# Feed-forward network: gate and softmax one group ahead, first layer's products parted two and two, weights prepared inside the pipeline's block

### What does this kernel compute?

```python
# xf: tokens after a layer norm, (n, 128); fc1_w, fc2_w (4, 128, 128); lora_A (4, 128, 16); lora_B (4, 16, 128)
gate_logits = jax.nn.softmax(xf @ gate_w.T, axis=-1)
thresholds = jax.nn.sigmoid(xf @ thr_w.T) * (1.0 / e)
adapted = gate_logits - thresholds
selected = (adapted >= 0).astype(xf.dtype)
weights = adapted * selected
wsum = jnp.sum(weights, axis=-1, keepdims=True)
wsum = jnp.where(wsum == 0, jnp.ones_like(wsum), wsum)
weights = weights / wsum
hidden = jax.nn.relu(jnp.einsum('ni,ehi->neh', xf, fc1_w))
lo = jnp.einsum('neh,ehr->ner', hidden, lora_A)
lo = jnp.einsum('ner,ero->neo', lo, lora_B)
expert_out = jnp.einsum('neo,edo->ned', lo, fc2_w)
out = jnp.einsum('ne,ned->nd', weights, expert_out)
```

### Which lines change?

The block that prepares the weights is dissolved. Its transpositions and copies stand at the head of the pipeline's block, the transposed matrices land in the two output banks (po), the zeroing goes to GpSimd, and the product M is made after the first group's last products. Gate, logits, softmax and weighing of group g + 1 stand in the turn of group g. TensorE's turn becomes: products 0 and 1 of g, transposition of g + 1, output of g - 1, gate of g + 1, products 2 and 3 of g, the weights' transposition of g, the rank products of g.

```diff
--- before.py
+++ after.py
@@ -1775,37 +1775,14 @@
         pt, pl, pg, pw = m.ps(), m.ps(), m.ps((P, 4, P)), m.ps()
         pf = [m.ps() for e in range(2)]
         po = [m.ps((P, 4, D)) for u in range(2)]
-        s_t, s_tc, s_dve = m.sem("t"), m.sem("tc"), m.sem("dve")
+        s_dve = m.sem("dve")
         (s_xn, s_turned, s_xT, s_fc1, s_hid, s_low, s_lowc, s_gate, s_gatec, s_exp, s_weight, s_wide, s_wT, s_wl, s_o, s_y, s_dve2) = (m.sem(n) for n in (
             "xn", "turned", "xT", "fc1", "hid", "low", "lowc", "gate", "gatec", "exp", "weight", "wide", "wT", "wl", "o", "y", "dve2"))
         s_store = two("store")
         G = NT // 4
         out_v = out.rearrange("b (t p) d -> p (b t) d", p=P)
-        with nc.Block() as block:
-            @block.tensor
-            def _(pe):
-                R_ = FEXP * LORA
-                for e in range(FEXP):
-                    nc.tensor.transpose(pt[:, P * e:P * e + P], raw[:, e, :], k["ident"][:, :])
-                nc.tensor.transpose(pl[:, 0:R_], raw[0:R_, 4, :], k["ident"][0:R_, 0:R_])
-                nc.tensor.transpose(pl[:, P:P + FEXP + 1], raw[0:FEXP + 1, 5, :], k["ident"][0:FEXP + 1, 0:FEXP + 1]).then_inc(s_t, 1)
-                pe.wait_ge(s_tc, 7)
-                for e in range(FEXP):
-                    ins = nc.tensor.matmul(pw[SLOT * e:SLOT * e + SLOT, 0:D], BT[:, e, :], fc2T[:, e, :], start=True, stop=True, skip_group_check=True)
-                ins.then_inc(s_t, 1)
-
-            @block.vector
-            def _(dve):
-                for t in (A[:, :, :], BT[:, :, :], gw[:, :]):
-                    nc.vector.memset(t, 0.0).then_inc(s_tc, 1)
-                dve.wait_ge(s_tc, 3)
-                dve.wait_ge(s_t, 1)
-                nc.vector.tensor_copy(A[:, :, 0:LORA], Ar[:, :, :]).then_inc(s_tc, 1)
-                nc.vector.tensor_copy(fc2T[:, :, :].rearrange("p a b -> p (a b)"), pt[:, :]).then_inc(s_tc, 1)
-                nc.vector.tensor_copy(BT[:, :, 0:LORA], pl[:, 0:FEXP * LORA].rearrange("p (e r) -> p e r", e=FEXP)).then_inc(s_tc, 1)
-                nc.vector.tensor_copy(gw[:, 0:FEXP + 1], pl[:, P:P + FEXP + 1]).then_inc(s_tc, 1)
-                dve.wait_ge(s_t, 2)
-                nc.vector.tensor_copy(M[:, :], pw[:, 0:D])
+        raw_t, fc2_t = po[0], po[1]
+        s_zero, s_raw, s_prep, s_M, s_Mc = (m.sem(n) for n in ("zero", "raw", "prep", "M", "Mc"))
         with nc.Block() as block:
             @block.vector
             def _(dve):
@@ -1855,25 +1832,42 @@
                     after(dve, s_store[u], 8 * (g - u))
                     nc.vector.tensor_tensor(yo[u][:, :, :], H[:, bass.ds(g * 4, 4), :], po[u][:, :, :], ALU.add).then_inc(s_y, 1)
 
+                def keep_gates():
+                    dve.wait_ge(s_zero, 3)
+                    dve.wait_ge(s_raw, 1)
+                    nc.vector.tensor_copy(gw[:, 0:FEXP + 1], raw_t[:, 1, 0:FEXP + 1]).then_inc(s_prep, 1)
+                    nc.vector.tensor_copy(A[:, :, 0:LORA], Ar[:, :, :]).then_inc(s_prep, 1)
+
+                def keep_rest():
+                    nc.vector.tensor_copy(BT[:, :, 0:LORA], raw_t[:, 0, 0:FEXP * LORA].rearrange("p (e r) -> p e r", e=FEXP)).then_inc(s_prep, 1)
+                    dve.wait_ge(s_raw, 2)
+                    nc.vector.tensor_copy(fc2T[:, :, :], fc2_t[:, :, :]).then_inc(s_prep, 1)
+
                 normalise(0, 0)
+                keep_gates()
+                normalise(1, 1)
+                keep_rest()
+                logits(0, 0)
+                weigh(0, 0)
                 for g, u, first, last, lead in pairs(dve, G):
-                    if not first:
-                        logits(g - 1, 1 - u)
+                    if first:
+                        dve.wait_ge(s_M, 1)
+                        nc.vector.tensor_copy(M[:, :], pw[:, 0:D]).then_inc(s_Mc, 1)
+                    else:
+                        add(g - 1, 1 - u)
                     if not last:
-                        normalise(g + 1, 1 - u)
-                    if not lead:
-                        add(g - 2, u)
-                    if not first:
-                        weigh(g - 1, 1 - u)
-                        product(g - 1, 1 - u)
-                logits(G - 1, 1)
-                add(G - 2, 0)
-                weigh(G - 1, 1)
-                product(G - 1, 1)
+                        logits(g + 1, 1 - u)
+                    if not (isinstance(g, int) and g >= G - 2):
+                        normalise(g + 2, u)
+                    if not last:
+                        weigh(g + 1, 1 - u)
+                    product(g, u)
                 add(G - 1, 1)
 
             @block.gpsimd
             def _(pool):
+                for t in (gw[:, :], A[:, :, :], BT[:, :, :]):
+                    nc.gpsimd.memset(t, 0.0).then_inc(s_zero, 1)
                 for g, u, first, last, lead in pairs(pool, G):
                     pool.wait_ge(s_weight, g + 1)
                     nc.gpsimd.tensor_tensor(wide[u][:, :, :].rearrange("p t (e r) -> p (t e) r", e=FEXP),
@@ -1903,17 +1897,15 @@
                     nc.scalar.copy(low[u][:, :], pl[:, :]).then_inc(s_lowc, 1)
 
                 keep_turned(0, 0)
+                exponent(0, 0)
                 for g, u, first, last, lead in pairs(act, G):
-                    if not first:
-                        keep_low(g - 1, 1 - u)
                     relu(g, u, (0, 1))
-                    if not first:
-                        exponent(g - 1, 1 - u)
+                    if not last:
+                        keep_turned(g + 1, 1 - u)
                     relu(g, u, (2, 3))
                     if not last:
-                        keep_turned(g + 1, 1 - u)
-                keep_low(G - 1, 1)
-                exponent(G - 1, 1)
+                        exponent(g + 1, 1 - u)
+                    keep_low(g, u)
 
             @block.tensor
             def _(pe):
@@ -1924,13 +1916,15 @@
                         ins = nc.tensor.transpose(pt[:, P * t:P * t + P], xn[u][:, t, :], k["ident"][:, :])
                     ins.then_inc(s_turned, 1)
 
-                def hidden(g, u):
-                    pe.wait_ge(s_xT, g + 1)
-                    for e in range(FEXP):
+                def hidden(g, u, experts):
+                    if 0 in experts:
+                        pe.wait_ge(s_xT, g + 1)
+                    for e in experts:
                         after(pe, s_hid, FEXP * g + e - 1)
                         nc.tensor.matmul(pf[e % 2][:, :], k["fc1T"][:, e, :], xT[u][:, :], start=True, stop=True).then_inc(s_fc1, 1)
 
                 def gate(g, u):
+                    pe.wait_ge(s_xT, g + 1)
                     after(pe, s_gatec, g)
                     for t in range(4):
                         ins = nc.tensor.matmul(pg[:, t, :], xT[u][:, P * t:P * t + P], gw[:, :], start=True, stop=True, skip_group_check=True)
@@ -1957,18 +1951,41 @@
                         ins = nc.tensor.matmul(po[u][:, t, :], low[u][:, P * t:P * t + P], M[:, :], start=True, stop=True, skip_group_check=True)
                     ins.then_inc(s_o, 1)
 
+                def weights_first():
+                    R_ = FEXP * LORA
+                    nc.tensor.transpose(raw_t[:, 0, 0:R_], raw[0:R_, 4, :], k["ident"][0:R_, 0:R_])
+                    nc.tensor.transpose(raw_t[:, 1, 0:FEXP + 1], raw[0:FEXP + 1, 5, :], k["ident"][0:FEXP + 1, 0:FEXP + 1]).then_inc(s_raw, 1)
+
+                def weights_rest():
+                    for e in range(FEXP):
+                        ins = nc.tensor.transpose(fc2_t[:, e, :], raw[:, e, :], k["ident"][:, :])
+                    ins.then_inc(s_raw, 1)
+
+                def weights_product():
+                    pe.wait_ge(s_prep, 4)
+                    for e in range(FEXP):
+                        ins = nc.tensor.matmul(pw[SLOT * e:SLOT * e + SLOT, 0:D], BT[:, e, :], fc2T[:, e, :], start=True, stop=True, skip_group_check=True)
+                    ins.then_inc(s_M, 1)
+                    pe.wait_ge(s_Mc, 1)
+
+                weights_first()
                 turn(0, 0)
+                weights_rest()
+                pe.wait_ge(s_prep, 2)
+                gate(0, 0)
                 for g, u, first, last, lead in pairs(pe, G):
-                    hidden(g, u)
+                    hidden(g, u, (0, 1))
                     if not last:
                         turn(g + 1, 1 - u)
                     if not first:
-                        turn_weights(g - 1, 1 - u)
-                    gate(g, u)
+                        output(g - 1, 1 - u)
+                    if not last:
+                        gate(g + 1, 1 - u)
+                    hidden(g, u, (2, 3))
+                    if first:
+                        weights_product()
+                    turn_weights(g, u)
                     ranks(g, u)
-                    if not first:
-                        output(g - 1, 1 - u)
-                turn_weights(G - 1, 1)
                 output(G - 1, 1)
 
             @block.sync
```

### What does the profiler show before the change?

One profiled execution on the slowest core, in us unless ns is written; L12 is line 12 of the kernel. 1 busy time (PEld: TensorE's weight loads), 2 busy tenths in 40 slices (PEclk: granted clock), 3 DMA queues, 4 the chain that ended last, 5 costly groups with the idle time before them and its releaser, 6 DMA issues. The chain is left out here.

```text
span 1563.6 us, 26003 instructions
## 1 busy us (share of the span) xinstructions
PE 1299.3 (83%) x9497; PEld 1012.6 (65%) x9497; DVE 1008.8 (65%) x2245; ACT 653.3 (42%) x1207; POOL 378.9 (24%) x264
## 2 busy tenths in 40 slices
PE   7838999989999869977599869998819999957886
PEld 5626777677677747762599848776718888834443
DVE  2637778877877634446899975983265687854543
ACT  3447657665666324422799612322110011014332
POOL 0012322231232000000000058888702322401111
PEclk7868999999999969998555559889969999979998
DMA  4000000000000001113100013346360000000001
GB/s 141 1 15 1 2 2 0 0 0 0 0 0 0 1 15 40 35 40 107 11 0 0 0 51 72 51 66 185 33 181 14 0 1 0 0 0 21 27 27 34
DMA packets 60138, 45.86 MB, mean 29 GB/s; under 512 B 13655, under 2 KB 54570, under 8 KB 59050
## 3 DMA queue, kind: packets, MB, share of 16 engines
q1 hardware_dynamic: 48356, 36.33, 7.6%
q0 software_dynamic: 11264, 8.66, 3.9%
q10 hardware_dynamic: 454, 0.01, 0.0%
HBM read 27.94 MB, written 17.04 MB: 29 GB/s over the span
## 5 line engine op out<-in xcount | busy, mean ns | idle before, releaser
L1574 POOL DMA_INDIRECT ex_sel<-rows,moe_lists x64 | 73.6, 1150 | 421.9 <-DVE moe_lists L1609 403.0
L1362 PE MATMUL banks<-moe_W,all_LM 128*128 (+1 forms) x512 | 117.2, 424 | 13.2 <-DVE all_LM L1459 13.2
L1362 PEld LDWEIGHTS banks<-moe_W,all_LM 128*128 128x128 f32 x512 | 112.3, 332 | 14.6 <-issue 10.8
L1501 POOL DMA_INDIRECT acc<-moe_y,moe_lists x64 | 107.6, 1682 | 23.9 <-issue 19.0
L2403 PE MATMUL banks<-sc_YF,sc_inv 128*128 128x256 f32 x448 | 99.7, 384 | 5.6 <-ACT all_HX L2431 5.6
L2431 ACT COPY all_HX<-banks 128x512 f32<-128x512 f32 x32 | 17.9, 591 | 198.4 <-DVE all_stats L2513 105.1
L2403 PEld LDWEIGHTS banks<-sc_YF,sc_inv 128*128 128x128 f32 x448 | 86.1, 193 | 18.6 <-issue 6.7
L669 ACT COPY at_pm<-banks 32x128 f32<-32x128 f32 (+1 forms) x192 | 56.6, 295 | 81.7 <-PE banks L837 79.8
L837 PE MATMUL banks<-at_qc,at_kc 32*128 32x128 f32 x1280 | 78.7, 292 | 8.6 <-DVE at_pm L1019 1.9
L1019 DVE TENSOR_TENSOR at_pm<-banks,at_see 128x768 f32<-128x768 f32 x64 | 58.2, 952 | 42.0 <-PE banks L837 42.0
L837 PEld LDWEIGHTS banks<-at_qc,at_kc 32*128 32x128 f32 x1280 | 63.3, 187 | 30.8 <-DVE at_pm L1019 14.3
(11 more groups left out here) (512 smaller groups left out, 3172.4 us busy)
## 6 DMA issues: line engine op xcount, KB each, us to landing
tok_tok<-in_x SPq DMA_DIRECT2D x4, 1024.0 KB, 8.9
acc<-all_HX SPq DMA_DIRECT2D x16, 256.0 KB, 2.3
rows<-rl_xn SPq DMA_DIRECT2D x16, 256.0 KB, 2.4
ex_W<-in_L_ffn_W SPq DMA_DIRECT2D x16, 256.0 KB
out<-ff_yo SPq DMA_DIRECT2D x16, 256.0 KB, 2.2
all_LM<-in_c_fwd SPq DMA_DIRECT2D x1, 2816.0 KB, 15.1
sc_inv<-in_c_inv SPq DMA_DIRECT2D x1, 2816.0 KB, 9.1
ex_sel<-rows,moe_lists POOLq DMA_INDIRECT x64
```

Source lines behind the costliest of these rows:

```text
L1362: ins = nc.tensor.matmul(ps[u][:, q, :], R[u][:, P * q:P * q + P], W2[:, i * 4 + u, :, :].rearrange("p a b -> p (a b)"), start=True, stop= ...
L1501: nc.gpsimd.indirect_dma_start(acc, bass.IndirectOffsetOnAxis(ap=lists[:, e, c:c + 1], axis=0), y[e % 2][:, c, :], None, compute_op=ALU.ad ...
L1574: nc.gpsimd.indirect_dma_start(sel[e % 2][:, c, :], None, rows, bass.IndirectOffsetOnAxis(ap=lists[:, e, c:c + 1], axis=0)).then_inc(s_gat ...
```

### What were the times without the change?

| what | value |
|---|---|
| median of 3 runs | 1565.85 us (1556.82 to 1571.95) |
| profiled execution, its own time | 1565.29 us |
| its span | 1563.6 us |
| granted TensorE clock, mean of the span | 0.864 of full |
| busy over the span: PE, DVE, ACT, POOL | 83%, 65%, 42%, 24% |
| first instruction of the weights' preparation (L1789) | 1394.83 us |
| granted clock from 1396 to 1407 us | 0.60 |
| granted clock from 1407 to 1540 us | 1.00 |
| granted clock from 1550 us on | 0.62 |
| PE busy from 1460 to 1480 us | 16.53 of 20.00 us |

### What was expected?

The prediction took TensorE's order of work to bound the kernel where the change acts. 20 us from fourteen groups and 9 us from the end, the start even, made 29 us less: 1537 us, range 1526 to 1549.

### Faster or slower?

Faster: a run takes 2.6% less time than it did.

The changed kernel took 1523.2 us (median of 4 executions, 1522.75 to 1525.61), the kernel before 1565.75 us (4 executions, 1556.82 to 1571.95). The ratio is 0.9736, 95% interval 0.9687 to 0.9784. In a later series the unaltered pair gave 1524.57 us (6 executions) and 1561.28 us (11), ratio 0.9776 (0.9742 to 0.9810).

The account below looks back on a forecast made before the run.

Parts of the forecast that it names:

- the steady groups: Feed-forward stage: each group falls from 9.30 to 7.9 us; fourteen groups times 1.4 us are 20 us less.
- the end: From the last group's first product to the last addition: about 10 us instead of 19.4, 9 us less.
- the start: Some 4 us of preparation before the first normalisation go, but group one is delayed by added work; counted as even.
- a new wait of 0.4 us for the last ReLU: In each group TensorE idles about 0.4 us before the low-rank products, as turning the weights covers only part of the ReLU.
- strongest way to the other side: Denser stage granted only TensorE's lower clock: about 12 us a group, time about 1600 us; slower was given chance 0.03.
- Nothing shorter is to be had: Claim that a feed-forward group could not go below the forecast's 7.9 us, because a second ring takes about 7.8 us.
- a second ring: Feed-forward group's loop from last ReLU through exponential, weighing, low-rank product, output, gate and two products back: about 7.8 us.

### Why the forecast's direction held and its time did not

The forecast took 29 us off the 1565.85 us of the kernel before: 20 us from the steady groups, 9 us from the end, nothing from the start. The measured medians are 42.5 us apart.

The main cause of the gain is that gate, softmax and weighing run one group ahead. Before, TensorE stood still 1.7 us in each steady group until the widened weights came. With them ready, that wait is gone. Moving this alone, with the products in a row and the preparation in its own block, took the stage from 166.1 to 131.8 us and the kernel from 1561.28 to 1526.46 us, and the whole change's stage takes 131.7 us. The change's other two parts about cancel. Moving the weights' preparation into the pipeline gains 4.4 us with the first-layer products parted (part of it by a clock that rose later in the kernel compared with) and 3.0 us with them in a row; parting them two and two costs 2.9 to 4.3 us. The rival, that the parting of the products carries the gain, is refuted: the parting alone left the kernel at 1563.63 us beside 1562.2 us, and undone in the changed kernel it left the stage 2.9 us shorter.

**The steady groups: mechanism right, size too small.** The forecast had a group fall from 9.30 to 7.9 us, with a new wait of 0.4 us for the last ReLU ahead of the rank products. Measured are 7.71 us: that wait is 0.25 us. The 13 groups between the third and the last take 100.2 us instead of 121.2, 21 us less, where 1.4 us each would have been 18. The forecast's strongest way to the other side, that the denser stage would be held at TensorE's lower clock and take about 1600 us, did not come: the granted clock was 1.00 from 1408 to 1509 us.

**"Nothing shorter is to be had": wrong.** The forecast added up a second ring, from the last ReLU over exponential, weighing, low-rank product, output, gate and two products back to that ReLU, to 7.8 us, and called it a floor. The changed kernel runs at 7.71 us, and with the products in a row at 7.48 us, with TensorE busy for 60.00 of 60.00 us. The ring was over-counted: in the changed kernel VectorE had the weighted rank products ready at 1456.72 us, 0.58 us before TensorE came to the output at 1457.30, so the ring needs about 7.1 us at most. It is another ring once the products stand in a row, and there the floor is TensorE's own work.

**The end: right in size, with a part that was not counted.** From the last group's first product to the end of the last addition 9.7 us remain of 19.4; the forecast said about 10, since the weights would lie ready. Some of the gain is the clock, which the forecast left out: before, the granted clock was 0.50 from 1556 us to the end, and the last eight output products took 2.08 us; after, it stayed at 1.00, and they took 1.16 us.

**The start: too cautious.** Preparation inside the pipeline was counted as even. From the first preparing instruction to the third group's first product the time fell from 25.4 to 21.8 us, 3.6 us, of which the forecast's 1.4 us for one group cover less than half. With the preparation put back in its own block the stage took 4.4 us longer, and 3.0 us longer where the products stand in a row. The engine also came to the full clock sooner: the granted clock was 0.50 for the first 6 us of the stage, against 10 us before.

These terms make 34.3 us (21.0, 9.7 and 3.6). Taken off 1565.85 us they give 1531.5 us, inside the forecast's range of 1526 to 1549.

**What put the time outside: on top of terms that were too small, everything ahead of the stage was taken as fixed.** Neither miss would have done it alone: the forecast's 29 us and the 7.8 us ahead of the stage would give 1529 us, inside the range as well. In the two profiled executions the stage starts 7.8 us apart, though the code up to there is the same. The kernel before, run again unaltered, started its stage at 1389.0 us in one trace and at 1394.8 us in the other: a pass of the embedding loop took 5.15 us where the granted clock over 23 us was 1.00, and 6.83 us where it was 0.72. The base of the sum, the median of three executions, lay 3.4 us above the median of 35 later ones, 1562.45 us. The kernel's 50 executions in all lie between 1556.3 and 1572.0 us, though its stage takes 166.1 us in both traces. The lowest times of the two kernels, 1556.32 and 1522.75 us, are 33.6 us apart, close to the 34.3 us of the stage. The Trainium skill, "TensorE: Matmul & The Clock Gate", Part 1, section "What's actually happening", says that the slow beginning is "run-variable", depending on where the hardware's free-running observation stands when the kernel starts. This case's traces agree in that one program meets different clocks in different executions; the 5.15 and 6.83 us are those of a loop that begins each of these passes at full speed, its first two products taking 1.12 us in both. The same section puts the penalty of the slow beginning below 1% of a typical kernel's span; the 35 executions of one series, whatever the sources of their spread, lie within 10.3 us, 0.7% of 1562. A forecast range for this kernel had to hold that spread as well as the doubt about the change.

**What stays open.** Ten executions of the changed kernel have a median of 1523.7 us, 1 us above their lowest; 35 of the kernel before have 1562.45 us, 4 us above theirs. All five traces with the softmax ahead show the 5.15 us pass, and one of three with it in the old place. But the better time does not go with every form of the change. With the preparation kept in its own block the time fell by 29.4 us (1562.2 to 1532.79) and the stage by 30.0; with the softmax moved and nothing else the time fell by 34.8 us and the stage by 34.3. With the whole change it was 42.5 and 36.7 us in two series against 34.3 in the stage, and with the products in a row 40.5 against 37.3. Whether the changed program meets the better clock more often, or these were so by chance, is not settled: no run changed the start of the program alone. In the profiled pair 34.3 us are the change's, shown within its stage; that the other 7.8 us lie ahead of the stage and go with the clock is shown, and that the change brings them is not.

### What carries over to other kernels?

Where the bottleneck engine waits in every pass for a chain of small operations on other engines, start that chain one pass earlier: here that alone took 1.8 us off the 9.3 of a group, and the serial end of the pipeline halved besides. Try each part of such a change by itself: the parting of the products, which looks like the natural companion, cost 2.9 us and hid most of what another part had gained. And compare two traces stage by stage before a difference is credited to a change: part of it can lie in stages that are the same in both.

### What did the hardware show that was not expected?

The embedding loop settled into two rhythms at the same code. A pass took 6.83 us with the mean granted clock at 0.72, TensorE going back and forth between its two levels of 1.2 and 2.4 GHz, or 5.15 us with the clock at 1.00. Eight products at the end of the pass took 3.25 us in the slower rhythm and 1.89 us in the faster; its first two took 1.12 us in both. Each rhythm held for several passes on end, and the 5.8 to 7 us between them stayed to the end of the program. In the slower rhythm the rows show TensorE busy for 23.00 of 23.00 us, in the faster one for 20.80. The Trainium skill, "TensorE: Matmul & The Clock Gate", section "HAM oscillation — how this bites in real kernels", tells of a loop whose waits throttle the engine anew in every pass. The 6.83 us passes agree in that the clock falls again and again; they differ in that the rows show no wait of TensorE there, and that the same loop also runs without the fall.
